# Sums of the values in a shared ring of four PSUM banks, with a new order of all steps

## The chip, the cores and the metric

The kernel runs on one core of one Trainium2 chip. The metric is device time in microseconds (us) of one execution, lower is better; a comparison takes the median of several runs on one chip.

## The reference: what is computed

Two transformer blocks, one after the other, on `x` of shape 4 x 512 x 128 (`B, N, D`), fp32. Each block has a self-attention with 16 heads of 64, a cross-attention to a context of 32 rows of 96 per batch, and a feed-forward of width 512, each behind an adaptive layer norm and with a residual. The first block rotates queries and keys (rope) and has a plain gelu; the second has no rotation and a gated gelu. Cut to what matters:

```python
# first block (L0); the second (L1) has no _rope and a gated _ff
attn_in = _adaln(x, cond, ln1_w, ...)            # layer norm, scaled and shifted by the condition
x = _attn(attn_in, attn_in, ...) + x             # self-attention
x = _attn(_adaln(x, ...), ctx_n, ...) + x        # cross-attention
h = gelu(_adaln(x, cond, ln2_w, ...) @ ff_w1 + ff_b1)
x = h @ ff_w2 + ff_b2 + x

def _attn(xq, ctx, ...):
    q, k = _rope(heads(xq @ wq)), _rope(heads(k_of_ctx))
    a = softmax(q @ k.T * DH ** -0.5)
    return merge_heads(a @ v) @ wo + bo
```

## The kernel before, in words

**Tiling.** A *unit* is one batch row of one layer: units 0 to 3 are layer 0, 4 to 7 layer 1. A unit has eight *pairs* of heads, numbered on through the kernel: pair `g` belongs to unit `g // 8`, so pairs 0 to 31 have rope and 32 to 63 have none. Every piece of work is a *step* with a name. Per pair: `q` and `k` project queries and keys (three matmuls of 512 columns each, lines 902 to 904, because operands are split into a high and a low float32r part); `rot_q`, `rot_k` rotate them (VectorE at L1494/L1495 out of PSUM, then two GpSimd operations, L835 and L837); `hi_*` (ScalarE) and `lo_*` (GpSimd in layer 0, VectorE in layer 1) split them; `sm` 0 to 3 are the scores of four row tiles (L1023, two heads side by side); `max` (VectorE, L1518) and `exp` (ScalarE, L1270, two per row tile) make the probabilities; `t` 0 to 5 transpose three quarters of them on TensorE (L1034, four transposes each) and `tc` 0 to 5 copy those out of PSUM (ScalarE, L1280), while the last quarter is transposed on VectorE (`b`) and travels through DRAM (`bs`, `bl`: DMAs of SyncE); `recip`, `r`, `rc`, `rd` invert the sums, transpose them, copy them and spread them over partitions through DRAM; `av` (L1060, sixteen matmul records) sums values by probabilities into a bank; `o` (VectorE, L1537) multiplies that bank by the spread reciprocals.

**Per unit** there are further steps that are put among the pairs of the next unit: `v` 0 to 7 (values), `out` (output projection, L1074), `res0` to `res2` (residual adds on VectorE), three norms (`norm`, four `root` steps, `normalise`, `turn` on TensorE L979, `shift`, `high`, `low`), the cross-attention (`cq` with `rot_cq` on GpSimd in layer 0, `cs`, `turn_c`, `cmax`, `csub` and `cnorm` on GpSimd, `cexp`, `csum`, `turn_p`, `cout` L1108), and the feed-forward (`gate`, `up`, `gelu`, `hid`, `fout` L1124).

**What sets the order.** There is no scheduler at run time. `PAIR_TIMES`, `UNIT_TIMES` and `ONCE_TIMES` hold a number for each step; `Plan` adds 17.0 per pair (136 per unit) and sorts all steps by it. Each engine's program, and SyncE's queue of DMAs, is the sorted list cut down to its own steps, run strictly in that order; every step waits on semaphores for what it reads. So the numbers are sort keys, not times.

**PSUM.** Eight banks: two `s_pair` of two banks each for the scores, three `pj_bank` and one `o_bank`. `RINGS` numbers the users of `pj_bank` round and round in the sorted order; `claim` makes TensorE wait until the step that held the slot one turn earlier has been read out (`evacuated` names that reader). `av` has `o_bank` for itself: `weigh` waits for `o` of the pair before, a whole pair earlier.

Of the kernel before, what the change touches and what calls it, by code (L numbers as in the profile page):

```python
# [76 lines left out]
def root_newton(dve, half_var, sq, y, step, n):  # L77
# [15 lines left out]
        "q": (-29.709,),  # L93
        "rot_q": (-25.631,),
        "hi_q": (-20.353,),
        "lo_q": (-17.601,),
        "k": (-23.296,),
        "rot_k": (-19.247,),
        "hi_k": (-16.33,),
        "lo_k": (-16.293,),  # L100
# [1 line left out]
        "max": (-5.394, -4.425, -0.914, -0.584),
        "exp": (-8.192, -7.147, -6.599, -5.67, -0.449, 0.247, 0.511, 0.59),
        "recip": (6.076,),
        "r": (7.073,),
        "rc": (6.955,),
        "t": (1.796, 2.235, 2.281, 3.875, 4.72, 4.99),
        "tc": (2.726, 2.963, 3.016, 3.501, 3.689, 4.988),
        "av": (17.679,),
        "o": (25.265,),  # L110
        "rd": (10.636,),
        "b": (2.446, 3.519, 4.854, 7.942),
        "bs": (1.317, 1.906),
        "bl": (3.94, 7.887),
    },
    False: {
        "q": (-17.356,),
        "hi_q": (-22.853,),
        "lo_q": (-16.836,),
        "k": (-16.943,),  # L120
        "hi_k": (-21.653,),
        "lo_k": (-16.86,),
        "sm": (-15.462, 0.282),
        "max": (-9.514, -8.313, -0.186, 0.037),
        "exp": (-11.817, -7.689, -6.907, -6.628, -1.666, -1.236, -0.848, -0.74),
        "recip": (5.414,),
        "r": (5.638,),
        "rc": (6.127,),
        "t": (2.255, 2.717, 2.814, 3.96, 4.33, 4.736),
        "tc": (1.48, 2.399, 3.001, 3.344, 3.953, 4.53),  # L130
        "av": (17.321,),
        "o": (28.435,),
        "rd": (15.325,),
        "b": (0.762, 2.265, 3.03, 5.022),
        "bs": (-0.039, 2.862),
        "bl": (4.484, 8.963),
# [29 lines left out]
        "csub": (177.73, 194.798, 199.311, 207.534),
        "cexp": (182.431, 195.355, 204.045, 210.528),
        "csum": (194.535, 205.376, 206.294, 213.057),
        "cnorm": (192.636, 203.326, 208.695, 210.015),
        "turn_p": (195.969, 209.086, 214.003, 215.712),  # L170
        "cout": (215.501, 220.165, 220.9, 220.901),
        "res1": (220.011,),
        "norm2": (220.329,),
        "root2": (221.746, 222.391, 223.053, 223.165),
        "normalise2": (223.492,),
        "bias2": (236.412,),
        "turn2": (225.043,),
        "shift2": (227.486,),
        "high2": (225.455,),
        "low2": (229.636,),  # L180
        "gate": (228.714, 229.317, 229.344, 230.089),
        "gelu": (228.18, 228.34, 228.341, 228.67),
        "fout": (250.179, 251.591, 253.471, 254.266),
        "res2": (256.79,),
# [1541 lines left out]
```

## Time and profile before

| | us |
|---|---|
| three runs: median (lowest to highest) | 1151.75 (1148.79 to 1152.27) |
| the profiled execution: time | 1150.12 |
| the profiled execution: span from first to last instruction | 1148.3 |
| TensorE busy in it | 1056.4 (92%) |
| VectorE busy | 872.3 (76%) |
| ScalarE busy | 775.9 (68%) |
| GpSimd busy | 427.7 (37%) |

The 1.8 us between the profiled time and its span lie around the program. Engines are PE (TensorE matmul), PEld (its weight load), DVE (VectorE), ACT (ScalarE), POOL (GpSimd) and SP (SyncE). The page's part on the chain that ended last puts 61% of the span on PE, 15% on DVE, 12% on POOL and 6% on ACT. By unit the ends of `out` stand at about 161, 302, 443, 585, 720, 847 and 974 us, so a unit of layer 0 takes about 141 us and one of layer 1 about 127.

### The profile page before, as it was taken

How to read it: one execution, taken by the hardware profiler on the slowest of the kernel's cores; microseconds unless marked ns; L12 is line 12 of the kernel's file. 1: busy time of each engine (PE TensorE's matmuls, PEld its weight loads, DVE VectorE, ACT ScalarE, POOL GpSimd, SP SyncE). 2: the span in 40 equal slices, each digit the busy share in tenths (PEclk: the TensorE clock that was granted, in tenths of full speed). 3: DMA queues.
4: the chain of work that ended last, by engine and by line, in shares of the span. 5: the costliest groups of instructions: out<-in, count | busy, mean ns of one | idle time of the engine just before them, and what ended most of it. 6: DMA issues, size and time to landing. Idle time of an engine off the chain costs nothing.

```text
span 1148.3 us, 20404 instructions
## 1 busy us (share of the span) xinstructions
PE 1056.4 (92%) x6398; PEld 684.3 (60%) x6398; DVE 872.3 (76%) x1881; ACT 775.9 (68%) x1827; POOL 427.7 (37%) x352
## 2 busy tenths in 40 slices
PE   3999999998999999998999989999999999999855
PEld 2666675565755666545665646765666666666454
DVE  7776859997599976999768976687749776786454
ACT  2787756667667676677766767678767787679501
POOL 2755437974389644896106400030002100120021
PEclk9999999999999999999999999999999999999976
DMA  7255443332322322223433394332323333233400
GB/s 202 69 143 162 148 129 111 93 84 69 96 67 74 94 80 77 77 77 97 104 93 109 103 137 135 86 104 63 103 76 102 93 80 97 65 94 76 118 1 9
DMA packets 140746, 108.99 MB, mean 95 GB/s; under 512 B 31456, under 2 KB 110176, under 8 KB 140640
## 3 DMA queue, kind: packets, MB, share of 16 engines
q1 hardware_dynamic: 139920, 106.39, 34.9%
q10 hardware_dynamic: 720, 1.31, 0.4%
q8 instruction: 52, 0.85, 0.3%
q14 instruction: 54, 0.44, 0.1%
HBM read 67.53 MB, written 40.11 MB: 94 GB/s over the span
## 4 chain that ended last, share of the span: by engine, by line
PE 61%; DVE 15%; POOL 12%; ACT 6%; issue 4%; DMA 1%; DVEq 0%; SPq 0%; ACTq 0%
PE o_bank L1060 14%; PE s_pair L1023 13%; PE pj_bank L1034 9%; PE pj_bank L902 5%; POOL rot_b L835 5%; PE pj_bank L1074 4%; PE pj_bank L903 4%; PE pj_bank L904 4%; DVE negmax L1518 4%; POOL cqT L837 3%; PE pj_bank L1108 3%; PE pj_bank L1124 3%; POOL rot_a L837 2%; ACT probs_a L1270 2%; ACT probsT L1280 2%
## 5 line engine op out<-in xcount | busy, mean ns | idle before, releaser
L1518 DVE TENSOR_REDUCE negmax<-s_pair 128x2 f32<-128x1024 f32 x256 | 303.1, 1213 | 82.3 <-PE s_pair L1023 81.7
L1280 ACT COPY probsT<-pj_bank 128x512 f32<-128x512 f32 x384 | 202.6, 600 | 132.4 <-PE pj_bank L1034 132.0
L1060 PE MATMUL o_bank<-probsT,v_sb 128*64 128x512 f32 x1024 | 238.3, 605 | 0.2 <-DMA probsT<-turned_s 0.2
L1270 ACT ACTIVATE probs_b<-s_pair,negmax 128x512 f32<-128x512 f32 x256 | 172.9, 688 | 66.8 <-DVE negmax L1518 66.4
L835 POOL TENSOR_TENSOR rot_b<-rot_b,rope_cs 128x512 f32<-128x512 f32 x95 | 124.8, 1314 | 162.8 <-DVE rot_b L1495 162.8
L1270 ACT ACTIVATE probs_a<-s_pair,negmax 128x512 f32<-128x512 f32 x256 | 174.2, 687 | 13.7 <-DVE negmax L1518 12.3
L859 POOL TENSOR_TENSOR c_probs<-c_probs,c_negmax 128x512 f32<-128x512 f32 x32 | 33.6, 1049 | 344.6 <-DVE c_negmax L1565 344.6
L1034 PE MATMUL pj_bank<-ident,probs_a 128*128 128x128 f32 x768 | 155.2, 284 | 4.6 <-DVE rot_b L1495 1.8
L1060 PEld LDWEIGHTS o_bank<-probsT,v_sb 128*64 128x64 f32 x1024 | 68.8, 138 | 137.2 <-issue 135.6
L1034 PE MATMUL pj_bank<-ident,probs_b 128*128 128x128 f32 x768 | 146.6, 273 | 0.0
L1023 PE MATMUL s_pair<-k_hi,q_hi 64*128 64x512 f32 x512 | 120.9, 461 | 22.7 <-ACT probs_a L1270 21.9
L1034 PEld LDWEIGHTS pj_bank<-ident,probs_a 128*128 128x128 f32 x768 | 87.9, 140 | 59.2 <-ACT probs_b L1270 22.3
L1023 PE MATMUL s_pair<-k_lo,q_hi 64*128 64x512 f32 x512 | 104.8, 397 | 0.0
L1023 PE MATMUL s_pair<-k_hi,q_lo 64*128 64x512 f32 x512 | 104.4, 396 | 0.0
L1023 PEld LDWEIGHTS s_pair<-k_hi,q_hi 64*128 64x128 f32 x512 | 49.5, 185 | 90.4 <-ACT probs_a L1270 44.5
L1034 PEld LDWEIGHTS pj_bank<-ident,probs_b 128*128 128x128 f32 x768 | 95.9, 141 | 0.0
L837 POOL TENSOR_TENSOR rot_a<-rot_a,rot_b 128x512 f32<-128x512 f32 x63 | 80.5, 1278 | 4.9
L1495 DVE STREAM_SHUFFLE rot_b<-pj_bank 128x512 f32<-128x512 f32 x96 | 70.6, 736 | 0.0
L826 POOL TENSOR_TENSOR x_new<-x_new,bias_rows 128x512 f32<-128x512 f32 x16 | 20.5, 1279 | 118.2 <-DVE h_f L1461 118.2
L1494 DVE TENSOR_TENSOR rot_a<-pj_bank,rope_cs 128x512 f32<-128x512 f32 x64 | 43.9, 685 | 26.9 <-PE pj_bank L904 25.3
L1552 DVE STREAM_TRANSPOSE turned_b<-probs_b 128x256 f32<-128x256 f32 x128 | 52.1, 417 | 10.3 <-ACT probs_b L1270 10.1
L1023 PEld LDWEIGHTS s_pair<-k_lo,q_hi 64*128 64x128 f32 x512 | 50.5, 188 | 11.2
(182 smaller groups left out, 1954.1 us busy)
## 6 DMA issues: line engine op xcount, KB each, us to landing
turned_s<-turned_b SPq DMA_DIRECT2D x512, 64.0 KB, 1.8
probsT<-turned_s SPq DMA_DIRECT2D x128, 256.0 KB, 2.7
r_sb<-r_s SPq DMA_DIRECT2D x128, 128.0 KB, 3.0
stage<-w SPq DMA_DIRECT2D x11, 256.0 KB, 3.1
vw_s<-x_new SPq DMA_DIRECT2D x8, 256.0 KB, 2.8
vw<-vw_s SPq DMA_DIRECT2D x32, 64.0 KB, 2.3
x_sb<-x SPq DMA_DIRECT2D x4, 256.0 KB, 3.2
probs_a<-w ACTq DMA_DIRECT2D x4, 256.0 KB, 5.4
```

The costliest lines, as they stand in the source:

```text
L835: pool.tensor_tensor(swapped, swapped, rope_cs[:, 1, :], ALU.mult).then_inc(S["sin_mul"], 1)
L837: pool.tensor_tensor(out, out, swapped, ALU.add).then_inc(S["rope_add"], 1)
L902: pe.matmul(out, a_hi, b_hi, start=True, stop=False)
L903: pe.matmul(out, a_lo, b_hi, start=False, stop=False)
L1023: ins = pe.matmul(out[:, head, :], q[half(head), c, ts], k[half(head), c, :], start=(n == 0), stop=(n == 2))
L1034: ins = pe.transpose(pj("t", g, i)[:, t * P:(t + 1) * P], prob_rows(g, t)[:, head, kt * P:(kt + 1) * P], ident[:, :])
L1060: ins = pe.matmul(o_bank[half(head), :], v_sb[:, kt, h * DH:(h + 1) * DH], probsT[:, kt, head, :], start=(kt == 0), stop=(kt == KT - 1))
L1270: act.activation(prob_rows(g, t)[:, head, :], scores("sm", g, t)[:, head, :], ACT.Exp, bias=negmax[:, g % 2, t, head:head + 1], accum_out= ...
L1280: act.copy(by_block(probsT[:, i // 2, i % 2, :]), pj("t", g, i).rearrange("p (t b n) -> p t b n", t=QT, n=BLK)).then_inc(S["pt_made"], 1)
L1495: dve.stream_shuffle(b2, bank_, SWAP).then_inc(S["rope_mul"], 1)
L1518: dve.tensor_reduce(negmax[:, g % 2, t, :], scores("sm", g, t)[:, :, :], AX_X, ALU.max, negate=True).then_inc(S["max_made"], 1)
L1552: dve.transpose(out.rearrange("p c (t n) -> p t c n", n=BLK), rows[:, :, (KT - 1) * P:].rearrange("p t (c n) -> p t c n", n=BLK)).then_inc ...
```

## The change

`av` becomes a member of the ring, the ring gets the eighth bank and has four slots, `o_bank` is gone, and `weigh` claims its slot as every other step does. The slot of an `av` is free again when its `o` is done. All three tables of numbers are replaced, which gives every engine another order; no instruction is added or taken away. The diff, with two of its some 150 table rows:

```diff
-PJ_SLOTS = 3
 PAIR_TIMES = {
     True: {
-        "sm": (-10.055, 0.26),
+        "sm": (-12.146, 0.723),
...
 def in_pj(step):
-    return step[0] in SIGNALS["pj_full"] or (step[0] in SIGNALS["acc_full"] and step[-1] == 0)
+    return step[0] in SIGNALS["pj_full"] or (step[0] in SIGNALS["acc_full"] + SIGNALS["av_done"] and step[-1] == 0)
+PJ_SLOTS = 4
...
-        o_bank = bank("o_bank")
...
             return {"turn": ("h_made", "shift", *i), "v": ("v_made", "v", *i), "t": ("pt_made", "tc", *i),
+                    "av": ("o_made", "o", i[0]),
...
-                    if g:
-
-                        pe.wait_ge(S["o_made"], at("o_made", "o", g - 1))
+                    claim("av", g, 0)
...
-                    ins = pe.matmul(o_bank[half(head), :], v_sb[:, kt, h * DH:(h + 1) * DH],
+                    ins = pe.matmul(pj("av", g, 0)[half(head), :], v_sb[:, kt, h * DH:(h + 1) * DH],
...
-                dve.tensor_tensor(oT[:, g % PAIRS, :].rearrange(tokens, t=QT, n=BLK), by_block(o_bank[:, :]),
+                dve.tensor_tensor(oT[:, g % PAIRS, :].rearrange(tokens, t=QT, n=BLK), by_block(pj("av", g, 0)),
```

What the new order does, at three places. Rows are TensorE's or VectorE's instructions in program order with their line, output and inputs; from `av` on the lines of the changed kernel are two lower (L1058 is `av`).

TensorE in layer 0, from `av` of pair 22 on; before:

```order
L1060 MATMUL o_bank<-probsT,v_sb 64x512 x8
L1034 MATMUL pj_bank1<-ident,probs_a 128x128 x2
L1034 MATMUL pj_bank1<-ident,probs_b 128x128 x2
L1034 MATMUL pj_bank2<-ident,probs_a 128x128 x2
L1034 MATMUL pj_bank2<-ident,probs_b 128x128 x2
L1034 MATMUL pj_bank0<-ident,probs_a 128x128 x2
L1034 MATMUL pj_bank0<-ident,probs_b 128x128 x2
L1034 MATMUL pj_bank1<-ident,probs_a 128x128 x2
L1034 MATMUL pj_bank1<-ident,probs_b 128x128 x2
L902 MATMUL pj_bank2<-h_hi,q_w_hi 128x512
L903 MATMUL pj_bank2<-h_hi,q_w_lo 128x512
L904 MATMUL pj_bank2<-h_lo,q_w_hi 128x512
```

The same place in the changed kernel:

```order
L1058 MATMUL pj_bank2<-probsT,v_sb 64x512 x8
L1023 MATMUL s_pair0<-k_hi,q_hi 128x512 x2
L1023 MATMUL s_pair0<-k_hi,q_lo 128x512 x2
L1023 MATMUL s_pair0<-k_lo,q_hi 128x512 x2
L1023 MATMUL s_pair1<-k_hi,q_hi 128x512 x2
L1023 MATMUL s_pair1<-k_hi,q_lo 128x512 x2
L1023 MATMUL s_pair1<-k_lo,q_hi 128x512 x2
L1034 MATMUL pj_bank3<-ident,probs_a 128x128 x2
L1034 MATMUL pj_bank3<-ident,probs_b 128x128 x2
L1034 MATMUL pj_bank0<-ident,probs_a 128x128 x2
L1034 MATMUL pj_bank0<-ident,probs_b 128x128 x2
L1034 MATMUL pj_bank1<-ident,probs_a 128x128 x2
```

The first two `sm` now stand between `av` and the `t`; the fourth `t` (the next rows) takes `pj_bank2` again, the slot of the `av`; `q` leaves the `t` and stands behind the last `sm`, ahead of the next `av`.

TensorE in layer 1, the end of pair 45's stretch, from the last `t` ahead of `r`; before:

```order
L1034 MATMUL pj_bank2<-ident,probs_a 128x128 x2
L1034 MATMUL pj_bank2<-ident,probs_b 128x128 x2
L1042 MATMUL pj_bank0<-ident,recips 8x128
L902 MATMUL pj_bank1<-h_hi,q_w_hi 128x512
L903 MATMUL pj_bank1<-h_hi,q_w_lo 128x512
L904 MATMUL pj_bank1<-h_lo,q_w_hi 128x512
L902 MATMUL pj_bank2<-h_hi,k_w_hi 128x512
L903 MATMUL pj_bank2<-h_hi,k_w_lo 128x512
L904 MATMUL pj_bank2<-h_lo,k_w_hi 128x512
```

The same stretch in the changed kernel, from the fourth `t` on:

```order
L1034 MATMUL pj_bank1<-ident,probs_a 128x128 x2
L1034 MATMUL pj_bank1<-ident,probs_b 128x128 x2
L902 MATMUL pj_bank2<-h_hi,q_w_hi 128x512
L903 MATMUL pj_bank2<-h_hi,q_w_lo 128x512
L904 MATMUL pj_bank2<-h_lo,q_w_hi 128x512
L1034 MATMUL pj_bank3<-ident,probs_a 128x128 x2
L1034 MATMUL pj_bank3<-ident,probs_b 128x128 x2
L1034 MATMUL pj_bank0<-ident,probs_a 128x128 x2
L1034 MATMUL pj_bank0<-ident,probs_b 128x128 x2
L1042 MATMUL pj_bank1<-ident,recips 8x128
```

In layer 1 the `sm` stood behind `av` already; here `q` has moved into the `t`, between the fourth and the fifth.

VectorE at the start of the program, from the last instruction of the condition's vectors (`vecs`) on; before:

```order
L1379 COPY vecs<-vecs 128x4x2
L1461 TENSOR_SCALAR h_f<-x_sb,mv,rstd 128x128 x4
L1394 SCALAR_TENSOR_TENSOR q_w_lo<-probs_a,q_w_hi 128x512
L1397 TENSOR_TENSOR k_w_lo<-probs_a,k_w_hi 128x512
L1394 SCALAR_TENSOR_TENSOR q_w_lo<-probs_a,q_w_hi 128x512
L1471 TENSOR_SCALAR h_f<-pj_bank,vecs 128x512
```

The same in the changed kernel:

```order
L1377 COPY vecs<-vecs 128x4x2
L1469 TENSOR_SCALAR h_f<-pj_bank,vecs 128x512
L1392 SCALAR_TENSOR_TENSOR q_w_lo<-probs_a,q_w_hi 128x512
L1511 TENSOR_TENSOR h_lo<-h_f,h_hi 128x512
L1395 TENSOR_TENSOR k_w_lo<-probs_a,k_w_hi 128x512
L1392 SCALAR_TENSOR_TENSOR q_w_lo<-probs_a,q_w_hi 128x512
```

`normalise` (now L1459) stands ahead of all of `vecs`, and `shift` (L1471, now L1469) ahead of the low parts of the weights.

## Rows read from the trace of the kernel before

**Rows 1.** The page: TensorE's busy share and those of the others.

```profile
PE 1056.4 (92%) x6398; PEld 684.3 (60%) x6398; DVE 872.3 (76%) x1881; ACT 775.9 (68%) x1827; POOL 427.7 (37%) x352
```

**Rows 2.** Windows: length, busy PE, PEld, DVE, ACT, POOL; PEclk, DMA share, GB/s.

```profile
0.00:27.20 27.20, 7.74 (x22) 5.50 (x23) 19.21 (x67) 7.40 (x12) 5.72 (x10) 1.00 0.77 214
27.20:161.30 134.10, 131.31 (x832) 88.14 (x833) 99.39 (x190) 104.26 (x256) 76.01 (x59) 1.00 0.47 135
161.30:302.30 141.00, 131.06 (x787) 82.29 (x786) 116.78 (x254) 94.26 (x223) 93.53 (x75) 0.99 0.34 91
...
720.40:847.10 126.70, 123.84 (x769) 80.44 (x769) 94.69 (x201) 96.15 (x226) 12.15 (x11) 1.00 0.33 89
...
1091.70:1148.30 56.60, 32.72 (x172) 28.25 (x172) 28.48 (x82) 7.79 (x11) 10.87 (x10) 0.72 0.02 5
```

**Rows 3.** Waits of TensorE, whole run: who, for whom, us, times, longest.

```profile
PE s_pair L1023 <- ACT probs_a L1270: 21.9, 22, 2.8
...
PE pj_bank L902 <- DVE rot_b L1495: 2.2, 3, 0.7
...
PE pj_bank L902 <- ACT cqT L1317: 0.2, 1, 0.2
```

**Rows 4.** Timeline of GpSimd, unit 1's cross-attention: start, us, instruction, [idle before].

```profile
185.75 1.62 POOL L835 TENSOR_TENSOR rot_b<-rot_b,rope_cs 128x512 f32<-128x512 f32 x1 [2.16 <-DVE rot_b L1495]
...
233.83 1.29 POOL L853 TENSOR_TENSOR k_lo<-rot_a,k_hi 128x512 fp32r<-128x512 f32 x1
```

**Rows 5.** Timeline of TensorE behind that.

```profile
262.30 0.49 PE L1023 MATMUL s_pair<-k_hi,q_hi 64*128 64x512 f32 x2 [2.85 <-ACT probs_a L1270]
...
264.65 0.63 PE L1023 MATMUL s_pair<-k_lo,q_hi 64*128 64x512 f32 x2
```

**Rows 6.** Timeline of TensorE, pair 22 in layer 0.

```profile
282.11 3.65 PE L1060 MATMUL o_bank<-probsT,v_sb 128*64 128x512 f32 x16
285.69 0.44 PE L1034 MATMUL pj_bank<-ident,probs_a 128*128 128x128 f32 x2
...
287.60 0.47 PE L902 MATMUL pj_bank<-h_hi,q_w_hi 128*128 128x512 f32 x1
287.92 0.40 PE L903 MATMUL pj_bank<-h_hi,q_w_lo 128*128 128x512 f32 x1
...
293.20 0.49 PE L1023 MATMUL s_pair<-k_hi,q_hi 64*128 64x512 f32 x2 [0.58 <-ACT probs_a L1270]
...
294.54 0.51 PE L1023 MATMUL s_pair<-k_hi,q_hi 64*128 64x512 f32 x2 [0.38 <-ACT probs_a L1270]
```

**Rows 7.** Timeline of TensorE behind an `av` of layer 1: two `sm`, first `t`.

```profile
828.04 0.50 PE L1023 MATMUL s_pair<-k_hi,q_hi 64*128 64x512 f32 x2
...
829.63 0.44 PE L1034 MATMUL pj_bank<-ident,probs_a 128*128 128x128 f32 x2
```

**Rows 8.** Timeline of everything at the end: `r` to `o`, pair 63.

```profile
1085.03 0.27 PE L1042 MATMUL pj_bank<-ident,recips 128*8 128x128 f32 x1
...
1090.99 0.69 DVE L1537 TENSOR_TENSOR oT<-o_bank,r_sb 128x512 f32<-128x512 f32 x1 [8.04 <-DMA r_sb<-r_s]
```

**Rows 9.** Timeline of ScalarE behind the `av` of rows 7.

```profile
830.32 3.03 ACT L1280 COPY probsT<-pj_bank 128x512 f32<-128x512 f32 x6 [2.64 <-PE pj_bank L1034]
833.19 0.75 ACT L1270 ACTIVATE probs_a<-s_pair,negmax 128x512 f32<-128x512 f32 x1
```

**Rows 10.** Timeline of TensorE: start of `av` of pairs 16 and 20.

```profile
176.29 1.94 PE L1060 MATMUL o_bank<-probsT,v_sb 128*64 128x512 f32 x8
...
244.15 2.37 PE L1060 MATMUL o_bank<-probsT,v_sb 128*64 128x512 f32 x10
```

**Rows 11.** Timeline of VectorE at the start.

```profile
8.41 0.23 DVE L1372 TENSOR_SCALAR vecs<-pj_bank,cols 128x4 f32<-128x4 f32 x1
...
10.33 1.11 DVE L1461 TENSOR_SCALAR h_f<-x_sb,mv,rstd 128x128 f32<-128x128 f32 x4
...
13.16 0.80 DVE L1471 TENSOR_SCALAR h_f<-pj_bank,vecs 128x512 f32<-128x512 f32 x1
```

More of the change, by code:

```diff
@@ L92 @@
     True: {
[L93 to L100, printed above, removed]
-        "sm": (-10.055, 0.26),
[L102 to L114, printed above, removed]
+        "q": (-32.111,),
+        "rot_q": (-29.431,),
+        "hi_q": (-22.575,),
+        "lo_q": (-22.579,),
+        "k": (-25.292,),
+        "rot_k": (-23.604,),
+        "hi_k": (-20.814,),
+        "lo_k": (-17.312,),
+        "sm": (-12.146, 0.723),
@@ new lines @@
+        "max": (-9.371, -8.983, 0.356, 0.376),
+        "exp": (-9.996, -9.139, -8.95, -8.73, 1.947, 1.951, 2.437, 2.93),
+        "recip": (6.747,),
+        "r": (8.634,),
+        "rc": (7.443,),
+        "t": (5.998, 6.461, 6.633, 7.416, 7.977, 8.433),
+        "tc": (5.802, 6.128, 6.446, 6.523, 6.696, 6.889),
+        "av": (21.161,),
+        "o": (21.813,),
+        "rd": (16.306,),
+        "b": (-1.794, 0.466, 6.262, 8.97),
+        "bs": (5.287, 7.614),
+        "bl": (10.114, 13.636),
@@ L115 @@
     },
     False: {
[L117 to L136, printed above, removed]
+        "q": (-25.876,),
+        "hi_q": (-27.16,),
+        "lo_q": (-24.301,),
+        "k": (-14.608,),
+        "hi_k": (-16.28,),
+        "lo_k": (-14.262,),
+        "sm": (-12.11, 3.82),
+        "max": (-8.82, -5.076, 1.978, 2.482),
+        "exp": (-5.083, -3.582, -3.384, -1, 1.328, 1.617, 1.69, 1.733),
@@ L166 @@
[L166 to L184, printed above, removed]
+        "norm0": (-45.18,),
+        "root0": (-44.264, -43.646, -43.097, -42.092),
+        "normalise0": (-41.141,),
+        "turn0": (-41.1,),
+        "shift0": (-39.962,),
+        "high0": (-41.142,),
@@ new lines @@
+        "cnorm": (188.072, 203.242, 211.496, 212.407),
+        "turn_p": (195.793, 210.039, 215.852, 216.072),
+        "cout": (215.191, 216.278, 221.774, 222.412),
+        "res1": (222.294,),
+        "norm2": (222.804,),
+        "root2": (223.014, 223.711, 224.373, 225.275),
+        "normalise2": (225.671,),
+        "bias2": (243.393,),
+        "turn2": (227.377,),
+        "shift2": (226.634,),
+        "high2": (227.253,),
+        "low2": (227.262,),
+        "gate": (228.982, 229.346, 234.15, 238.816),
@@ new lines @@
+    ("ctxt", 0): (-12.977,),
+    ("ctxc", 0): (-19.507,),
+    ("vt", 0): (-0.016, 0.259),
+    ("vtc", 0): (-5.001, 3.251),
+    ("kt", 0): (0.985, 2.136),
+    ("krot",): (2.91, 3.283),
+    ("vw", 0): (30.719, 32.177, 50.75, 66.295),
+    ("vwc", 0): (33.896, 36.596, 51.97, 71.506),
+    ("vwl",): (155.952, 630.991),
+    ("adl",): (38.855,),
+    ("ada", 1): (60.831,),
+    ("vecs", 1): (62.097,),
+    ("cxl", 1): (67.386,),
+    ("cql",): (64.585,),
+    ("ctxt", 1): (69.292,),
+    ("ctxc", 1): (71.589,),
@@ L274 @@
+    ("kwld",): (639.614,),
 }
```

208 lines of the change are left out of this document (101 added, 107 removed).

## The prediction

> **What bounds the kernel now.** The page comes first. TensorE is busy for 1056.4 of 1148.3 us [rows 1], so 91.9 us is all that an order of the same instructions can win, as long as their durations stay. The windows say where those 91.9 us lie [rows 2]: 19.5 in the first 27 us and 23.9 in the last 57, where one unit runs as a chain with nothing beside it; 2.8 in unit 0's own pairs; 9.9 in a unit of layer 0; 2.9 in a unit of layer 1 (126.70 less 123.84). The other units of each layer read like the one shown. So layer 1 has next to nothing to give, and layer 0 has some 10 us per unit, three times over.
>
> The list of waits names the releasers [rows 3]. 21.9 us, the largest entry, are `sm` that wait for ScalarE's `exp` of the scores two places earlier. Waits for a shared bank are those whose releaser is the reader of the bank's former content: thirteen groups, from the 2.2 us for a rotation to the 0.2 us for the copy of a `cq`, together 13.8 us. That small sum is the first thing to see: three slots were hardly too few.
>
> The second is GpSimd. Its 37% is an average: it is busy for 93.53 of the 141.00 us of a layer-0 unit and 12.15 of the 126.70 of a layer-1 unit [rows 2]. In the cross-attention of unit 1 it has no gap from 185.75 to the end of pair 21's `lo_k` at 235.1 [rows 4]: rotations of six queries and keys, eight rotations of `cq`, `lo`, `csub`, `cnorm`, 49 us in a row. TensorE could not go through that stretch much faster: its `cs` and `sm` need what GpSimd makes. The rest of a layer-0 unit's loss stands behind the cross-attention, where the next norms run on VectorE beside the pairs. Its largest single wait there is 2.85 us in one `sm`, and behind it TensorE's matmuls are slow for a while, 0.63 us for one [rows 5] that takes 0.40 elsewhere [rows 6].
>
> **The change part by part.** Durations are from the profiled execution, so the sum is made against its 1150.12 us, which is 1.6 below the median of the three runs.
>
> *Prices.* Pair 22's rows [rows 6] give `av` 3.58 us (282.11 to 285.69), a `t` 0.48 (four from 285.69 to 287.60), `q` or `k` 0.78, `v` 0.70 without a change of its operands; two `sm` take 1.59 [rows 7].
>
> *The ring.* A slot more for the short steps is worth at most the 13.8 us above. Against it stands that `av` now holds a slot until its `o`: the fourth member of the ring after it (in a plain layer-0 pair the fourth `t`) must wait for `o`. From the start of `r` to the start of `o` the end of the program takes 6.0 us, DMAs included, and `o` takes 0.69 [rows 8], 6.7 in all. From `r` to that fourth `t` the new order has `r` itself (0.27), `k` and `q`, two `sm`, `av`, two `sm` and three `t`: 0.27 + 1.56 + 1.59 + 3.58 + 1.59 + 1.44 = 10.0 us. What hides the wait is thus 3.3 us, less whatever SyncE's queue holds ahead of the spreading DMA; `rd` there stands behind both `bl`, which wait for the last `b`, as before. If the reciprocals are in time, only `o` itself stands behind the end of `av`, and three us of `sm` and `t` cover its 0.69. I take 0. If the cover goes, each us costs up to 64 us, once per pair.
>
> *Layer 0, plain pairs.* Pair 22 is the example. It waits 0.58 and 0.38 us, about 1.0, ahead of its last two `sm` [rows 6], since only `r`, `k` and one `v` stand between them and the first two. In the new order six `t` (2.9), `r` (0.27), `k` and `v` (1.48) stand there, and the way on ScalarE is that of layer 1 today: the first copy starts 2.28 us after the end of `av` (828.04, [rows 7]), the six `tc` take 3.03 and the first `exp` behind them starts at 5.15 [rows 9]. With two `exp` of 0.75 and their signals the third `sm` can start 6.75 us after `av`; TensorE reaches it at 1.59 + 2.9 + 0.27 + 1.48 = 6.2. The fourth waits 0.5 by the same two clocks. Again 1.0 us. Worth 0.
>
> *Layer 0, cross-attention* (units 0 to 2). I went through pairs 16 to 21 with these durations, every engine in its new order. The stretch goes from `av` of pair 16 (176.29) over that of pair 20 (244.15) [rows 10] to that of pair 22. GpSimd starts its dense part later (the rotation of key 19 stands behind `shift` and two `max` on VectorE, 11.9 us after `av` of pair 16 starts, where the first operation now stands at 9.5), and has done `lo_k` of pair 21 at 57.3 after that `av`; today it is 58.8 [rows 4, 10]. But now the first `sm` of pair 21 stands ahead of the `t` and not behind them, so 12.3 us of TensorE's work instead of 9.0 follow until `av` of pair 20. From `av` 16 to `av` 20: 69.7 instead of 67.9 us. The two pairs behind it gain about as much, since there `gate` and `turn` of the next unit stand in other places and the `exp` are no longer late: 36.7 instead of 38.0 [rows 6, 10]. With 0.7 us for one `v` that has moved into this stretch, the unit comes out at 106.4 us against 105.8 plus 0.7: a gain of 0.1, taken as 0.5 for the three. A hand count of six pairs is good to 3 us per unit, so the bounds are -9 and +9.
>
> *Layer 1.* `q` between the `t` delays the last two of them and puts `hi_q` among the `tc`. The pairs with little between `r` and the third `sm` then wait: 1.2 us in the sixth pair of a unit, 0.55 in the seventh, 1.05 in the first, by the same two clocks as above; with what is left of the waits for norms and banks 3.0 per unit, against the 2.9 of today. In addition a change of operands costs TensorE something: the first matmul of `q` behind the `t` takes 0.47 us, the second 0.40 [rows 6]. With `q` among the `t` there is one such change more in each pair, 0.07 us, or 0.6 per unit. 0.7 per unit in 3.6 units: +2.5 us. Bounds 0 (the fourth slot takes the bank waits) and +6.
>
> *Start.* `vecs` takes 1.9 us (8.41 to 10.33) and stands ahead of `normalise` (1.11) today, and three low parts of weights ahead of `shift`, which starts at 13.16 [rows 11]. With `normalise` first, the turned input is ready when `vecs` ends at 11.5, and `shift` runs at once: 1.65 us earlier, and with it the first projection, rotation and first scores (27.2 today, the end of the first window [rows 2]). The first `av` comes 2.1 earlier, as TensorE waits 0.5 less until there. In pairs 0 to 7, which lose next to nothing now (2.8 in all, the second window [rows 2]), the waits of plain pairs come in, 1.5 us. Sum -0.6, bounds -2.1 and +2.
>
> *End.* The last `b` of pair 63 stands behind `o` of pair 62 now, some 2.5 us later, so its DMA, and behind it the reciprocals', land up to 0.5 later: +0.5. The chain of the last unit is in the same order but for `gate` and `up`.
>
> Sum: 0 + 0 - 0.5 + 2.5 - 0.6 + 0.5 = +1.9. 1150.1 + 1.9 = **1152.0 us**, which is no change.
>
> **A rule to weigh.** The trace gives 13.8 us as all that TensorE waits for shared banks [rows 3]. The Trainium skill, Perfetto Trace Analysis, section Matmuls, says that independent matmul groups should rotate through different PSUM banks, so that the evacuation of one lies beside the next group's matmuls. By it a fourth bank in the rotation is a gain, the first rival below. The trace bears it out only as far as those 13.8 us, and `av` pays with its own bank.
>
> **The rivals.**
>
> *The banks pay.* All thirteen groups of bank waits go, and nothing else changes: 1152.0 - 13.8 = 1138.2. For it: the ring has a slot more for all `t`, `q`, `k`, `v`. Against it: `av` holds one slot of four for its 3.58 us and the `o` behind it in each pair, so the others have three again for a third of the time. 12%.
>
> *Layer 0 takes on layer 1's shape.* The 9.9 us of a layer-0 unit fall to layer 1's 2.9, since the `sm` now stand between `av` and `t` in both: 3 x 7 = 21 us, so 1152.0 - 21 = 1131; half of that, 1141, where GpSimd holds the middle. For it: the 1.0 us of pair 22 and the 2.85 us at 262.30 are waits for `exp` [rows 5, 6], of a kind that layer 1 hardly has. Against it: GpSimd's 49 us without a gap. It decides itself by whether that stretch starts earlier than at 9.5 us after `av` of the first pair. 20%.
>
> *VectorE's second norm stops TensorE* (slower). The new order puts three of the four `root` steps of the next unit's norm between two `max`, and TensorE's `turn` of it ahead of the last two `sm` and of `gate`. By hand TensorE stands 3.4 us there, beside 1.6 us ahead of the first `gate`. Each is in the sum; but behind 2.85 us of idleness the matmuls took 0.63 instead of 0.40 [rows 5], and six such rows, two `sm`, cost 1.4 us. If these stands are longer than 3.4 us, since VectorE comes to them late from the `cq` rotations, everything behind moves: 3 us and a slow stretch of 1.4 in each of three units, 13 us, 1165. It decides from the point where `low` of the third norm ends later than 13 us after the last `sm` ahead of it. 25%.
>
> *The reciprocals come too late* (slower). If SyncE's queue adds more than the 3.3 us of cover, the fourth `t` waits; with 0.3 us in each of 64 pairs, 1171. 6%.
>
> **How the numbers follow.** No change 37%; banks 12% and layer 0 20% on the fast side; the norm 25% and the reciprocals 6% on the slow side. About 0.3%, 3.5 us, is what a measurement of this kernel can tell from no change. So faster by more than that 0.32, within 0.37, slower 0.31. The forecast's own range is 1147 to 1155. The range that should hold 8 in 10 reaches to half of the layer-0 rival and to the norm rival's time, 1139 to 1165; it leaves out the full 21 us and the reciprocals.
>
> **What would show it.** First scores some 1.6 us earlier than 27.2; TensorE's waits for `o` of nothing; the 21.9 us for `exp` down, but new waits for `turn` (L979) and for `low` behind it of about 5 us per unit; GpSimd as dense as now, its stretch starting about 2 us later; units of layer 1 half a us longer, with `sm` waits of 0.5 to 1.2 us that they don't have today. Wrong it is if layer-0 units change by more than 3 us or layer-1 units by more than 1.5, or if any `t` waits for VectorE's `o`.

## The result, and the profile after

The changed kernel takes 1171.49 us, the median of four runs (1170.38 to 1172.57), against 1150.52 for the kernel before in the same comparison: a ratio of 1.0185, 95% interval 1.0165 to 1.0206. It is slower by some 21 us, where the forecast was 1152.0 and the range ended at 1165. The profiled execution has a span of 1170.8 us, 22.5 more than before. Lines from `av` on are two lower than before.

The page, busy engines:

```profile
PE 1055.6 (90%) x6398; PEld 693.4 (59%) x6398; DVE 876.7 (75%) x1881; ACT 765.3 (65%) x1827; POOL 427.9 (37%) x352
```

TensorE is busy for 1055.6 us, as before (1056.4, [rows 1]); by the page, all of the difference is idle time. To see where it arises, the start of each pair's `av` is set against the same `av` before (both from the timelines of TensorE):

| pair | 0 | 8 | 16 | 24 | 32 | 37 | 38 | 46 | 54 | 62 | end |
|---|---|---|---|---|---|---|---|---|---|---|---|
| later than before, us | 0.4 | 4.9 | 8.1 | 10.7 | 16.2 | 15.5 | 26.2 | 24.1 | 22.0 | 19.9 | 22.5 |

So unit 0 loses 4.5 us, the three units with a cross-attention beside them 3.2, 2.6 and 5.5, one single pair 10.7, and each unit of layer 1 behind it **gains** 2.1. The windows by unit that answer to [rows 2] (columns as there; the borders are again the first scores and the starts of `out`):

```profile
0.00:25.60 25.60, 7.35 (x22) 5.39 (x23) 18.69 (x66) 6.85 (x11) 5.72 (x10) 0.90 0.82 227
...
170.00:314.20 144.20, 131.70 (x785) 84.26 (x785) 116.75 (x254) 93.95 (x227) 93.49 (x75) 0.98 0.32 87
745.70:870.30 124.60, 121.00 (x770) 81.08 (x769) 95.60 (x201) 93.44 (x224) 12.17 (x11) 1.00 0.34 90
```

A layer-1 unit is 2.1 us shorter than in [rows 2], yet its idle time is not smaller (3.6 against 2.9): the gain sits in TensorE's *busy* time, 121.00 against 123.84. The list of TensorE's waits (who, for whom, us, times, longest) shows what stands where the 21.9 us for `exp` of [rows 3] stood first:

```profile
PE pj_bank L979 <- DVE h_f L1459: 18.9, 14, 4.9
PE pj_bank L902 <- DVE h_lo L1511: 17.7, 16, 3.7
PE s_pair L1023 <- ACT probs_a L1268: 11.3, 19, 2.2
PE pj_bank L1058 <- DMA probsT<-turned_s: 9.9, 3, 9.3
...
PE pj_bank L902 <- DVE q_lo L1504: 6.2, 11, 1.1
PE s_pair L1023 <- POOL k_lo L853: 5.3, 6, 1.2
...
PE pj_bank L1034 <- DVE oT L1535: 1.1, 1, 1.1
```

`exp` fell by 10.6 us; the waits for `normalise` at `turn` and for `low`, the first two rows, rose by 5.9 and 2.9. And one `av` now waits 9.3 us for a DMA. Around it, SyncE's queue first, then TensorE (start, us, instruction, [idle before]):

```profile
690.64 0.35 SPq L737 DMA_DIRECT2D r_s<-r_row  x1
691.17 5.27 SPq L732 DMA_DIRECT2D kw_hi<-kw_s  x4
696.48 7.24 SPq L732 DMA_DIRECT2D kw_lo<-kw_s  x4
703.82 1.69 SPq L763 DMA_DIRECT2D probsT<-turned_s  x1
705.60 1.11 SPq L745 DMA_DIRECT2D r_sb<-r_s  x2
```

```profile
696.23 3.65 PE L1058 MATMUL pj_bank<-probsT,v_sb 128*64 128x512 f32 x14
709.21 1.97 PE L1058 MATMUL pj_bank<-probsT,v_sb 128*64 128x512 f32 x2 [9.34 <-DMA probsT<-turned_s]
711.10 0.79 PE L1023 MATMUL s_pair<-k_hi,q_hi 64*128 64x512 f32 x2
```

This is `kwld`, the load of the folded cross-attention keys of layer 1, once in the program. Its eight DMAs keep SyncE's queue busy for 12.5 us. In the new order it stands between `rc` of pair 37 and that pair's second `bl`, which brings the last quarter of `probsT`; before, it stood ahead of both `bs` of pair 37. TensorE stops for 9.3 us, and the next `sm` starts with a row of two matmuls of 0.79 us where such a row takes 0.50 [rows 7].

The start has a second loss. TensorE, then ScalarE:

```profile
25.62 0.80 PE L1023 MATMUL s_pair<-k_hi,q_hi 64*128 64x512 f32 x2 [0.24 <-DVE k_lo L1504]
...
50.41 5.35 PE L1058 MATMUL pj_bank<-probsT,v_sb 128*64 128x512 f32 x16 [1.95 <-ACT v_sb L1240]
```

```profile
49.26 0.62 ACT L1252 CAST k_hi<-rot_a 128x512 fp32r<-128x512 f32 x1 [1.42 <-POOL rot_a L837]
49.78 0.58 ACT L1240 COPY v_sb<-pj_bank 128x512 f32<-128x512 f32 x1
```

The first scores come at 25.62, 1.6 us earlier, as forecast. Then ScalarE waits for GpSimd's rotated key ahead of the copy of the fourth `v`; `av` waits for that copy, and runs for 5.35 us where it takes 3.65 [rows 6]. The wait comes with the order, the slow run does not: in e3_kwld and e5_bs below, which have the same order here, the first `av` waits 1.9 us too and then takes 3.65, at a granted clock of 1.00 from this `av` to the next (the upper of its two levels, 2.4 GHz), where the mean is 0.90 here, with a part at the lower level, 1.2 GHz.

### The profile page after: what moved, and what is told of

It reads as the page before. It is cut to its first block, busy times and chain, and to the rows that moved or that the text cites. A ratio compares the mean times of both kernels' runs of the same rounds, so it can differ in the third digit from the quotient of the medians.

```text
span 1170.8 us, 20404 instructions
## 1 busy us (share of the span) xinstructions
PE 1055.6 (90%) x6398; PEld 693.4 (59%) x6398; DVE 876.7 (75%) x1881; ACT 765.3 (65%) x1827; POOL 427.9 (37%) x352
## 4 chain that ended last, share of the span: by engine, by line
PE 51%; DVE 14%; POOL 13%; ACT 9%; issue 6%; SPq 3%; DMA 2%; DVEq 0%; ACTq 0%
PE pj_bank L1058 14%; PE s_pair L1023 12%; PE pj_bank L1034 7%; POOL rot_b L835 5%; PE pj_bank L1072 4%; PE pj_bank L902 3%; ACT probsT L1278 3%; ACT probs_a L1268 3%; POOL cqT L837 3%; PE pj_bank L903 3%; PE pj_bank L904 3%; PE pj_bank L1122 2%; DVE negmax L1516 2%; POOL rot_a L837 2%; DVE h_f L1459 2%
## 5 line engine op out<-in xcount | busy, mean ns | idle before, releaser
L1278 ACT COPY probsT<-pj_bank 128x512 f32<-128x512 f32 x384 | 199.8, 603 | 164.3 <-PE pj_bank L1034 164.1
L1058 PE MATMUL pj_bank<-probsT,v_sb 128*64 128x512 f32 x1024 | 248.3, 612 | 11.8 <-DMA probsT<-turned_s 9.9
L1268 ACT ACTIVATE probs_b<-s_pair,negmax 128x512 f32<-128x512 f32 x256 | 172.9, 687 | 57.9 <-DVE negmax L1516 57.1
L1058 PEld LDWEIGHTS pj_bank<-probsT,v_sb 128*64 128x64 f32 x1024 | 71.4, 139 | 154.8 <-issue 130.9
L1034 PE MATMUL pj_bank<-ident,probs_a 128*128 128x128 f32 x768 | 150.5, 278 | 2.1 <-DVE oT L1535 1.1
L1023 PE MATMUL s_pair<-k_hi,q_hi 64*128 64x512 f32 x512 | 122.9, 465 | 18.5 <-ACT probs_a L1268 11.3
L1034 PEld LDWEIGHTS pj_bank<-ident,probs_a 128*128 128x128 f32 x768 | 93.5, 140 | 32.1 <-issue 23.7
L1535 DVE TENSOR_TENSOR oT<-pj_bank,r_sb 128x512 f32<-128x512 f32 x64 | 43.2, 675 | 60.3 <-PE pj_bank L1058 38.3
L837 POOL TENSOR_TENSOR rot_a<-rot_a,rot_b 128x512 f32<-128x512 f32 x63 | 82.9, 1316 | 4.9
L1550 DVE STREAM_TRANSPOSE turned_b<-probs_a 128x256 f32<-128x256 f32 x128 | 55.2, 431 | 33.9 <-ACT probs_a L1268 33.6
L1492 DVE TENSOR_TENSOR rot_a<-pj_bank,rope_cs 128x512 f32<-128x512 f32 x64 | 43.0, 671 | 21.1 <-PE pj_bank L904 19.2
```

The costliest lines, as they stand in the source:

```text
L837: pool.tensor_tensor(out, out, swapped, ALU.add).then_inc(S["rope_add"], 1)
L1023: ins = pe.matmul(out[:, head, :], q[half(head), c, ts], k[half(head), c, :], start=(n == 0), stop=(n == 2))
L1034: ins = pe.transpose(pj("t", g, i)[:, t * P:(t + 1) * P], prob_rows(g, t)[:, head, kt * P:(kt + 1) * P], ident[:, :])
L1058: ins = pe.matmul(pj("av", g, 0)[half(head), :], v_sb[:, kt, h * DH:(h + 1) * DH], probsT[:, kt, head, :], start=(kt == 0), stop=(kt == KT ...
L1268: act.activation(prob_rows(g, t)[:, head, :], scores("sm", g, t)[:, head, :], ACT.Exp, bias=negmax[:, g % 2, t, head:head + 1], accum_out= ...
L1278: act.copy(by_block(probsT[:, i // 2, i % 2, :]), pj("t", g, i).rearrange("p (t b n) -> p t b n", t=QT, n=BLK)).then_inc(S["pt_made"], 1)
```

## The experiments

Times are medians; "before" stands for the kernel before in the same comparison (1150.0 to 1151.7). The order tables of the two kernels are called old and new.

### The ring without the order, the order without the ring

The first run has the four shared slots and the old tables, with one number moved: `o` earlier. With `o` where the old order has it the engines would wait for each other for good. By the tables `o` of pair 12, for one, stands on VectorE behind the `shift` of a norm; that `shift` reads a `turn` which TensorE reaches only behind the fourth `t` of pair 13; and on a shared ring that `t` needs the slot which this `o` has to free. (The `max` that the expectation names is not the cause: it reads `sm` that stand ahead of that `t`.)

```diff
 # e1_ring: the changed kernel with the old tables
-        "o": (25.265,),      # layer 0
+        "o": (22,),
-        "o": (28.435,),      # layer 1
+        "o": (22,),
```

> The ring alone: four shared slots with the order of before; only o is moved (key 25.3 in layer 0 and 28.4 in layer 1, now 22 in both), since in the old order o stands behind max of scores that TensorE reaches only after a t that needs the slot of that av. Theory A (the order cost the time, the fourth bank gains): the t of a layer-1 unit go from 22.9 to about 21.1 us of TensorE's time and those of layer 0 by about 1 us, so 1150.5 less 8 to 12 = 1139 to 1143. Theory B (the ring itself costs: av holds a slot until o): TensorE waits for oT at t, q or k, 0.1 to 0.3 us per pair, 1155 to 1170.

Measured: 1179.66 us, ratio 1.0234 (1.0203 to 1.0265). Theory B had the sign, but the time lies above both ranges. In layer 1 a unit is shorter by 1.3 us (125.5 against 126.8, pairs 48 to 56). In layer 0 `av` falls back in four places, by 5.1 us over pairs 4 to 6, 8.1 over 12 to 14, 8.5 over 20 to 22 and 6.3 over 28 to 30, and the largest new waits name `o`:

```profile
PE pj_bank L1034 <- DVE oT L1535: 17.2, 7, 2.9
PE pj_bank L979 <- DVE oT L1535: 5.4, 3, 1.8
```

One of them, behind the cross-attention of unit 0, on VectorE and on TensorE (timelines):

```profile
280.50 0.81 DVE L1469 TENSOR_SCALAR h_f<-pj_bank,vecs 128x512 f32<-128x512 f32 x1 [2.29 <-PE pj_bank L979]
282.08 0.69 DVE L1511 TENSOR_TENSOR h_lo<-h_f,h_hi 128x512 fp32r<-128x512 f32 x1 [0.76 <-ACT h_hi L1233]
282.69 0.44 DVE L1550 STREAM_TRANSPOSE turned_b<-probs_b 128x256 f32<-128x256 f32 x1
283.05 0.65 DVE L1535 TENSOR_TENSOR oT<-pj_bank,r_sb 128x512 f32<-128x512 f32 x1
```

```profile
283.75 0.44 PE L1034 MATMUL pj_bank<-ident,probs_a 128*128 128x128 f32 x2 [2.41 <-DVE oT L1535]
```

`o` stands behind `shift` and the low part of a norm, and TensorE's `t` waits 2.4 us for it. So an `av` that shares the ring can make a delay of VectorE ahead of `o` a delay of TensorE. The new order puts `o` early and, in layer 0, the `sm` between `av` and `t`; the changed kernel has only 1.1 us of such waits. The other half of the change alone:

```diff
 # e2_order: the kernel before with the new tables (av in a bank of its own, three shared slots)
```

> The order alone: the new tables with a bank of its own for av and three shared slots. Theory A: it loses the gain of the fourth bank, 1.8 us per layer-1 unit and 1 per layer-0 unit, so 1171.5 plus 8 to 12 = 1180 to 1184. Theory B: it is as fast as before or near it, 1150 to 1160, as the slot held by av was the cost.

Measured: 1231.03 us, ratio 1.0686 (1.0664 to 1.0708). Theory A had the sign and a fraction of the size. A unit of layer 1 takes 8 to 10 us more than before, one of layer 0 some 6 to 11. The new order needs four slots, and in layer 0 the ring needs an order with `o` early; in layer 1 the ring gains without the new order.

### The load in SyncE's queue

```diff
 # e3_kwld: the changed kernel, with
-    ("kwld",): (639.614,),
+    ("kwld",): (646.5,),     # behind rd of pair 37, ahead of bs of pair 38
```

> The changed kernel with one number changed: the load of the folded keys of layer 1 (kwld, eight DMAs, 12.5 us of SyncE's queue) stands behind rd of pair 37, not between rc and the second bl of pair 37. Theory A (SyncE's queue held back the last quarter of probsT, on which av of pair 37 waits 9.3 us): 1171.5 less 8 to 10.7 = 1161 to 1163.5, the wait of av for turned_s gone or under 2 us. Rival: the wait turns up again at the next pair, since the 12.5 us stand ahead of bs of pair 38 now; 1169 to 1172.

Measured: 1165.72 us (1161.15 to 1168.64), ratio 1.0133: 5.8 less than the changed kernel in the medians, 11.5 in the profiled executions. TensorE's wait of 9.3 us is gone; the place of the load was its cause. That the median won less than 8 speaks for the rival in part: behind the load, `bs` of pair 38 is late now, and pair 38's `av` waits 0.7 and 0.9 us for it in this run's profile, 2.2 and 0.9 in that of the run called e5_bs below.

### Three more causes tried

All three are on top of e3_kwld.

```diff
 # e5_bs: layer 0
-        "bs": (5.287, 7.614),
+        "bs": (5.287, 7.4),      # the second ahead of rc (7.443)
```

> e3_kwld with one number more changed: in layer 0 the second bs of a pair stands ahead of rc in SyncE's queue, as before, not behind it. Theory A (the last quarter of probsT came late since its DMAs stood behind rc, which waits for the reciprocals' row): the last records of av of pairs 1 to 6 no longer wait 0.4 to 1.0 us, 3.5 us in all, so 3 us below e3_kwld (1165.7): about 1162 to 1163. Rival: those waits come from the DMAs' landing beside the loads of weights, then it is within 1 us of e3_kwld.

Measured: 1159.67 us (1159.20 to 1162.13), ratio 1.0080 (1.0065 to 1.0094), 6.0 below e3_kwld, and clear of its interval (1.0115 to 1.0151). From the first `av` to that of pair 8 its profile takes 3.6 us less than that of e3_kwld, as expected, though the `av` of pair 2 still lasts 4.7 us. In the changed kernel's layer 0 the second `bs`, and the `bl` behind it, stood behind `rc`, which waits for ScalarE's row. SyncE's queue for pairs 2 and 3, and the `av` of pair 3, which lasts 4.68 us instead of 3.65:

```profile
92.24 0.28 SPq L737 DMA_DIRECT2D r_s<-r_row  x1
93.02 1.77 SPq L755 DMA_DIRECT2D turned_s<-turned_b  x4
...
96.14 0.32 SPq L763 DMA_DIRECT2D probsT<-turned_s  x1
```

```profile
96.96 4.68 PE L1058 MATMUL pj_bank<-probsT,v_sb 128*64 128x512 f32 x16
```

These waits lie inside `av`, between its records; of the 9.9 us that the list of waits gives for them all but 0.6 are pair 37's.

```diff
 # e8_v: unit 0's fourth v
+                if (u, name) == (0, "v"):
+                    times = times[:3] + (12.5,) + times[4:]     # was 18.4
```

> e3_kwld with the fourth v of unit 0 (the last that av of pair 0 needs) ahead of the second half of sm of pair 1, on TensorE and on ScalarE. Theory D (av of pair 0 waits 1.95 us for ScalarE's copy of that v, and its matmuls then take twice as long for 1.7 us): the first av starts about 48.5 instead of 50.4 us and takes 3.65 instead of 5.35, 3 to 3.6 us off 1165.7: 1162 to 1163. Rival: exp of pair 1 then comes later by the copy, and the wait turns up at the t of pair 1: within 1 us.

Measured: 1159.73 us (1159.23 to 1166.56), ratio 1.0095 (1.0070 to 1.0120), 6.0 below e3_kwld in the medians; but the two intervals overlap, so this run does not settle what the entry is worth. In its profile the first `av` starts at 48.8, against 49.6 in e3_kwld's, waits 0.6 us for the copy instead of 1.9, and lasts 4.1; at pair 8 it is 0.3 us ahead. With e5_bs's edit beside it (e9_all below, against e5_bs) it is 2.6 us ahead there.

```diff
 # e6_norm: units 1 to 3, and q of their first pair
+FIRST_LATER = {                    # the old numbers plus 3.9
+    "norm0": (-38.355,),
...
+    "q": (-25.809,),
```

> e3_kwld with the first norm of units 1 to 3 and q of their first pair as late as the old order had them (their old numbers plus 3.9, the distance by which av's numbers moved in the tables of layer 1), all else as in the new order. Theory C (the loss of a layer-0 unit, 3.2 us, is the norm of the next unit that now stands between max of the last but one pair, with TensorE waiting 1.9 + 1.6 + 1.4 us for turn and the low part): pair 20 of each unit goes from 22.7 to about 20 us and 1165.7 falls by 6 to 9, to 1157 to 1160. Rival: the place only moves, and the old wait of sm for exp there, 2.9 us with slow matmuls behind it, is back: within 2 us of e3_kwld, or slower.

Measured: 1192.94 us, ratio 1.0371, 27 slower than e3_kwld. Theory C falls: with the next unit's norm and that `q` back in their old places, the same stretch behind the cross-attention loses 10.0 and 9.2 us against the kernel before (pairs 12 to 14 and 20 to 22), where e3_kwld loses 0.4 and 0.7. The window of its second half in unit 1 shows 18.09 us of TensorE's work in 23.60, at a clock of 0.78:

```profile
282.00:305.60 23.60, 18.09 (x99) 13.57 (x98) 12.72 (x29) 10.01 (x27) 8.22 (x7) 0.78 0.17 42
```

So the early norm and `q` are needed by the rest of the new order; they are not what it loses by.

### All repairs together, and one step more

e9_all joins e5_bs and e8_v, and cuts the load in two:

```diff
-    ("kwld",): (646.5,),
+    ("kwld",): (646.5, 680.5),
-            def load_keys():
+            def load_keys(half_):
-                for i, tile in enumerate((kw_hi, kw_lo)):
+                for i, tile in ((half_, (kw_hi, kw_lo)[half_]),):
```

> The changed kernel with all three repairs: the second bs ahead of rc in layer 0, the fourth v of unit 0 earlier, and the load of the folded keys cut in two, its high half behind rd of pair 37 and its low half behind rd of pair 39. Theory A: with 5.5 and 7.1 us in two gaps of SyncE's queue in place of 12.6 in one, av of pair 38 no longer waits 2.2 + 0.9 us with slow matmuls behind it, 4 to 5 us below e5_bs: 1155 to 1156, what is left above before being layer 0's units (about 9 us) less layer 1's gain (about 7). Rival: the halves delay bs of pairs 38 and 40 and two waits take the place of one: 1159 to 1161.

Measured: 1152.07 us (1147.37 to 1155.91, ten runs), ratio 1.0006 (0.9988 to 1.0025). The two halves go through SyncE's queue, and the longest wait of any `av` for its last quarter is 0.4 us:

```profile
689.36 5.20 SPq L734 DMA_DIRECT2D kw_hi<-kw_s  x4
720.16 6.75 SPq L734 DMA_DIRECT2D kw_lo<-kw_s  x4
```

So 19.4 of the 21 us go with three entries of the tables: two that order SyncE's queue, one of them now cut in two, and one that orders a `v` on TensorE and its copy on ScalarE. That holds for the three together; the share of each is less sure. What is left is close to a draw between the layers. In the profiled run `av` of pair 8 starts 2.2 us earlier than before, that of pair 32 11.3 later, that of pair 62 only 2.2 later. The layer-0 loss was tried once more:

```diff
 # e13_bias: e9_all, layer 0
-        "bias0": (70.426,),
+        "bias0": (76.5,),       # on GpSimd behind the last cnorm
```

> e9_all with one number more changed: the addition of the bias to the next unit's input (bias 0, 1.28 us on GpSimd) stands behind the last cnorm of the cross-attention in layer 0, as before, and not between its last two csub. Theory E (in the new order GpSimd's dense part sets the end of the cross-attention, so each operation put into it costs its own time per unit): 1.3 us off each of units 1 and 2 and about as much at the one behind, 1152.1 less 2.5 to 4 = 1148 to 1149.5, and the residual behind the cross-attention 1.3 us nearer to av of pair 12 and 20. Rival: the end of the cross-attention hangs on csum and max on VectorE, then it is within 1 us of e9_all.

Measured: 1154.89 us (1149.87 to 1156.15, twelve runs), ratio 1.0029 (1.0014 to 1.0044): not faster than e9_all, and pairs 8 to 24 lose 7.1 us in its profile as they lose 7.0 in that of e9_all. Theory E falls too: the end of the cross-attention doesn't hang on that operation.

### Versions meant to beat both

```diff
 # e4_old0_new1: ring of four throughout, o at 22, old numbers up to pair 39
+        for g in range(UNITS * PAIRS):
+            for name, times in (PAIR_OLD if g < 40 else PAIR_TIMES)[g < B * PAIRS].items():
```

> Ring of four, the order of before (with o at 22) up to pair 39 and the new order from pair 40 on. Theory A (the new order of layer 1 gains 2.1 us per unit with the ring, that of layer 0 and the one load in SyncE's queue lose 27): 1150.5 less 6 to 7 in layer 1, less what the ring gives in layer 0, 0 to 6: 1138 to 1144. Theory B (the ring costs in layer 0 with the old order): 1150 to 1165. Rival on layer 1: its gain is the ring's alone, then this is within 1 us of the first of these four.

Measured: 1183.93 us, ratio 1.0286. Layer 0 loses as in e1_ring, the seam, where one order hands over to the other, another 12 us (pairs 38 to 44), and behind it the units gain again (from 44.2 us later at pair 44 to 39.8 at pair 60, two units on).

```diff
 # e10_hybrid40, e11_hybrid39: own bank up to the seam, the ring behind it
+SEAM, SEAM_UNIT, SHIFT = 40, 5, 3.0      # 39 in the second
+                apart = apart and s != ("av", SEAM, 0)
+                slot = slots - 1 if apart and s[0] == "av" else n % (slots - apart)
```

> The order of before, with av in a bank of its own beside three shared ones, up to pair 39; from pair 40 on the new order (all its numbers less 3.0) with the four banks as one ring. Theory: layer 0 and SyncE's queue as before, three units of layer 1 faster by 2.1 us each: 1151.5 less 6 = 1144 to 1146. Rival: the seam, where the two orders' numbers don't fit, costs what it cost with the ring of four throughout (about 12 us between pairs 38 and 44): 1155 to 1158.

> As the run before with the seam one pair earlier, at pair 39. Theory: 1144 to 1146 again, as the seam lies in plain pairs. Rival: 1155 to 1158, and the two runs differ in the seam's place alone.

Measured: 1164.69 (ratio 1.0108) and 1157.84 us (1.0055). Up to pair 36 both follow the kernel before within 0.6 us; the seam costs 18 and 12 us by pair 40, and over the two units from pair 44 to 60 both gain 4.3. The rival held: the gain of layer 1 is there, and the seam costs more than it.

```diff
 # e12_ring1: old tables, the ring from pair 40 on
+                if name == "o" and g >= SEAM:
+                    times = (O_FROM_SEAM,)          # 22
```

> The kernel before with one edit: from pair 40 on the four banks are one ring and o stands at 22 in place of 28.4, so that it frees the slot of its av in time; up to pair 39 av has its own bank, and the order is that of before throughout. Theory: the gain of the four slots in layer 1 with the old order, which took 1.3 to 1.6 us off each unit in the first run of all (e1_ring, pairs 46 to 62), with layer 0 untouched: 1151 less 3 to 4.5 = 1146.5 to 1148. Rival: o ahead of rot, max or low holds VectorE up in layer 1 and gives it back: 1151.

Measured: 1149.99 us (twelve runs), ratio 1.0004 (0.9992 to 1.0016). From pair 46 to 62 it gains 2.9 us, about what the first run promised, and pairs 38 to 42 lose 3.6. No kernel here beats the one before by more than its interval.

## Why the prediction was wrong

By the table of the first section the changed kernel falls behind by 4.9 us up to pair 8 and by 11.3 more up to pair 32, gains 0.7 up to pair 37, loses 10.7 in that pair, gains 6.3 up to pair 62 and loses 2.6 to the end: 22.5 in all. The sum had -0.6 for the first of these, -0.5 for the second, no term for pair 37, +2.5 for layer 1 and +0.5 for the end. So the steps that failed are SyncE's queue, which no term of the sum prices for the last quarter of `probsT`; layer 0's cross-attention, put down as a draw; and the start. Layer 1 failed too, the other way.

**The ring**, taken at 0: nearly right for this order. One `t` of pair 37 waits 1.1 us for `o`; the forecast had none, and called any such wait a sign of being wrong. The rival with late reciprocals did not happen; that its 1171 is near the measured time is chance.

**The slot's worth**, at most 13.8 us, and layer 1 at +0.7 per unit: wrong in sign, as a unit gains 2.1. The list of waits holds only gaps between records, and a record of two transposes is drawn 0.38 us long while the next pair of them can follow after 0.22. A wait shorter than the difference leaves no gap. Before, the last two `t` of pair 51 and what follows them:

```profile
893.15 0.43 PE L1034 MATMUL pj_bank<-ident,probs_a 128*128 128x128 f32 x2
893.42 0.38 PE L1034 MATMUL pj_bank<-ident,probs_b 128*128 128x128 f32 x2
893.64 0.44 PE L1034 MATMUL pj_bank<-ident,probs_a 128*128 128x128 f32 x2
893.91 0.38 PE L1034 MATMUL pj_bank<-ident,probs_b 128*128 128x128 f32 x2
894.22 1.02 PE L1108 MATMUL pj_bank<-vw,c_probsT 128*128 128x128 f32 x7
```

After, those of pair 50:

```profile
902.86 0.38 PE L1034 MATMUL pj_bank<-ident,probs_a 128*128 128x128 f32 x2
903.08 0.38 PE L1034 MATMUL pj_bank<-ident,probs_b 128*128 128x128 f32 x2
903.30 0.38 PE L1034 MATMUL pj_bank<-ident,probs_a 128*128 128x128 f32 x2
903.52 0.38 PE L1034 MATMUL pj_bank<-ident,probs_b 128*128 128x128 f32 x2
903.74 0.27 PE L1042 MATMUL pj_bank<-ident,recips 128*8 128x128 f32 x1
```

A `t` took 0.49 and 0.58 us there (893.15 to 893.64 to 894.22) and takes 0.44 now, without a gap in either. Summed from start to start over pairs 40 to 48, the `t` fell from 22.9 to 21.1 us, the last matmuls of the projections from 11.2 to 9.2, while `r` and `sm` rose by 2.0. e1_ring shows 21.5 for the `t` over the like stretch with the old order, and a whole unit there is 1.3 us shorter, so 1.3 of the 2.1 come with the shared slots and the earlier `o`, without the new order. My `t` of 0.48 us in the prices was itself a mean over such waits. The Trainium skill's rule (Perfetto Trace Analysis, section Matmuls) that independent groups should rotate through different banks is borne out in layer 1 by these numbers, while e1_ring shows its price where the evacuation is late.

**Layer 0, cross-attention**, -0.5 with bounds of 9 either way: the three units came out at +11.3. First the names: the `av` at 176.29, 244.15 and 282.11 of [rows 6] and [rows 10] are those of pairs 8, 12 and 14, and [rows 4] shows the cross-attention of unit 0 beside them; the prediction calls them pairs 16, 20, 22 and unit 1. The next unit reads alike (67.9 us from `av` of pair 16 to that of pair 20 before, as from 8 to 12), so the forecast can be held against it. There the first half of the hand count held. `lo_k` of pair 21 ends 57.9 us after `av` of pair 16 (forecast 57.3), `av` of pair 20 starts 70.2 us after it (69.7):

```profile
325.35 3.65 PE L1058 MATMUL pj_bank<-probsT,v_sb 128*64 128x512 f32 x16
...
395.53 0.65 PE L1058 MATMUL pj_bank<-probsT,v_sb 128*64 128x512 f32 x2
...
433.70 3.65 PE L1058 MATMUL pj_bank<-probsT,v_sb 128*64 128x512 f32 x16
```

The units ahead of it and behind it took 71.6 and 71.0 us for the like stretch, against 67.9 and 68.8 before, so there even this half was 1.9 and 0.5 us worse than counted. The second half failed. From pair 20 to pair 22 it took 38.2, where the forecast was 36.7, counted as a gain of 1.3 on the kernel before; against it the three units lose 0.4, 0.7 and 4.1 in these two pairs. The stands that the rival on VectorE's norm names are there: over the whole run the waits at `turn` and for `low` are 18.9 and 17.7 us now, against these before:

```profile
PE pj_bank L902 <- DVE h_lo L1513: 14.8, 18, 3.4
PE pj_bank L979 <- DVE h_f L1461: 13.0, 7, 4.9
```

But they are no longer than the hand count had them, 3.4 and 1.6 us: 3.0 and 1.6 over pairs 12 to 14, 3.0 and 1.3 over 20 to 22. What failed is "the `exp` are no longer late". Over pairs 28 to 30 `sm` waits 2.5 us for `exp`. Over pairs 12 to 14 e5_bs, with the same order there, has 32.3 us of TensorE's work at a clock of 1.00, and the changed kernel 33.2 at 0.96; yet both take 38.3 us, since in e5_bs `sm` waits 1.2 us for `exp` and in the changed kernel 0.3. So TensorE's own pace does not set the time of these two pairs.

Some stretches also run at a lower clock that did not before: 0.92 from 232 to 253 us, in a stretch whose counterpart before shows 1.00:

```profile
232.00:253.00 21.00, 18.38 (x112) 12.23 (x112) 19.37 (x35) 12.73 (x33) 19.47 (x17) 0.92 0.28 76
```

That costs 1.4 us: from pair 11 to pair 12 it is 21.0 us here and 19.6 in e5_bs, at 1.00. Why `exp` comes late in these two pairs stays open. The place of the norm (e6_norm) and a bias in GpSimd's dense part (e13_bias) were tried, and moving them back gained nothing.

**Layer 0, plain pairs**, worth 0: right; from `av` of pair 14 to that of pair 16 the `sm` wait 1.0 us for `exp` both before and after, and pair 22 takes 13.5 us after, 13.3 before.

**Start**: the first scores come 1.6 us earlier as worked out, but the step "the first `av` comes 2.1 earlier" failed (it comes 0.4 later), as did the 1.5 us for pairs 0 to 7 (4.5). I followed TensorE and VectorE and not ScalarE's and SyncE's queues: the copy of `v` behind a cast that waits for GpSimd, the second `bs` behind `rc`. e5_bs shows the second, 3.6 us; e8_v shows the wait for the first, 1.9 us that fall to 0.6.

**SyncE's queue**: the largest miss in one place. The ring's term names this queue for the reciprocals' DMA only, and no term has it for the last quarter of `probsT`, which goes the same way. I followed `rd` and the `bl` of a common pair, and not the once-only steps. The pair in which `kwld` stands loses 10.7 of the 22.5 us of the profiled execution, and e3_kwld takes TensorE's stop away.

**End**: +0.5 forecast, 2.6 measured from `av` of pair 62 to the last instruction. Not the order alone: in e9_all, with the same order there, this part is 0.6 us shorter than before. From `av` of pair 62 to that of pair 63 the granted clock is 0.73 in the changed kernel and 1.00 in e9_all.

The forecast of 1152.0 is what e9_all measured, but by terms that miss in opposite directions (in its profile +13.5 us from pair 8 to pair 32, -9.0 from there to pair 62): that is luck, and no support for the sum.

## What to carry to other kernels

When an order is replaced as a whole, go through every queue once from end to end, DMA issue first, and look for the long one-off entries: moving three of some 150 entries, and cutting one of them in two, took back 19.4 of the 21 us here. Idle time between records understates waits that are shorter than the modelled tail of an instruction; sum start to start of the same kind of step instead. And a buffer that is shared by a ring takes over the latest of its readers: move that reader forward in its engine's order before the buffer is shared.
